# A decoder block on one core: x in two token halves from two DMA queues, VectorE's copies of x ahead of its merged weights, context transposes ahead of the gates

## What was changed

x is cut by tokens: half 0 holds tokens 0 to 31 of every batch, half 1 tokens 32 to 63. Each half comes as four transfers of 128 KB (32 partitions each), half 0 from the SyncE queue and half 1 from ScalarE's queue, ahead of its small Wg2 transfers. The four transpose jobs are ordered half by half; ScalarE and VectorE each copy one bank of each half. Wk is multiplied half by half, half 0 as soon as its two banks are copied. VectorE's merged weights move behind the squares of k. The context's two transpose jobs and their copies on ScalarE move from behind the gates to ahead of them. The later reload of x for the residual keeps its form.

```diff
--- before.py
+++ after.py
@@ -269,18 +269,21 @@
             jobs.append((kind, key, by))
 
         for n in range(4):
-            job("xt", n, by="act" if n < 2 else "dve")
-        for kind, by in (("k", "dve"), ("q", "act"), ("v", "dve")):
+            job("xt", n, by="act" if n % 2 == 0 else "dve")
+        for half in range(2):
+            for hh in range(KT):
+                job("k", hh, half, by="dve")
+        for kind, by in (("q", "act"), ("v", "dve")):
             for hh in range(KT):
                 for half in range(2):
                     job(kind, hh, half, by=by)
         for half in range(2):
             job("beta", half, by="act")
+        for n in range(2):
+            job("ctxt", n, by="act")
         for hh in range(KT):
             for half in range(2):
                 job("gate", hh, half, by="act")
-        for n in range(2):
-            job("ctxt", n, by="act")
         for n in range(4):
             job("xwvt", n, by="act")
         for n in range(3):
@@ -347,7 +350,10 @@
                     load(xn[:, half * 4 * D:(half + 1) * 4 * D].rearrange("p (i d) -> p i d", d=D),
                          flat[half * 512:(half + 1) * 512, :].rearrange("(i p) d -> p i d", p=P), "x")
 
-            load_x()
+            for bb in range(4):
+                load(xn[32 * bb:32 * bb + 32, 0:4 * D].rearrange("p (i d) -> p i d", d=D),
+                     x.rearrange("(i b) t d -> b t i d", b=4)[bb, 0:T // 2], "x0")
+
             for t, w, name in ((wk, Wk, "wk"), (wq, Wq, "wq"), (wv, Wv, "wv"), (wbeta, Wbeta, "wb"), (wg1, Wg1, "wg")):
                 load(t[:, :].rearrange("p (k n) -> p k n", k=KT), w.rearrange("(k p) n -> p k n", p=P), name)
 
@@ -443,26 +449,33 @@
 
             pe.wait_ge(sem("consts"), 2)
             for n in range(4):
-                kt_, half = n // 2, n % 2
+                half, kt_ = n // 2, n % 2
                 if kt_ == 0:
-                    pe.wait_ge(sem("ld_x"), 32)
+                    pe.wait_ge(sem("ld_x%d" % half), 64)
                 bk = open_job("xt", n)
                 for t in range(4):
                     i = half * 4 + t
                     last = nc.tensor.transpose(bank(bk, P, t * P), xn[:, i * D + kt_ * P:i * D + (kt_ + 1) * P], ident[:, :])
                 done(last)
 
-            for n in range(4):
-                wait(emptied_by(n))
-            for kind, w in (("k", wk), ("q", wq), ("v", wv)):
+            def projected(kind, w, hh, half):
+                bk = open_job(kind, hh, half)
+                for k in range(KT):
+                    last = mm(bank(bk), w[:, k * D + hh * P:k * D + (hh + 1) * P],
+                              xt[:, k * B * T + half * BANK:k * B * T + (half + 1) * BANK], start=k == 0, stop=k == KT - 1)
+                done(last)
+
+            pe.wait_ge(sem("ld_wk"), 16)
+            for half in range(2):
+                wait(emptied_by(2 * half))
+                wait(emptied_by(2 * half + 1))
+                for hh in range(KT):
+                    projected("k", wk, hh, half)
+            for kind, w in (("q", wq), ("v", wv)):
                 pe.wait_ge(sem("ld_w" + kind), 16)
                 for hh in range(KT):
                     for half in range(2):
-                        bk = open_job(kind, hh, half)
-                        for k in range(KT):
-                            last = mm(bank(bk), w[:, k * D + hh * P:k * D + (hh + 1) * P],
-                                      xt[:, k * B * T + half * BANK:k * B * T + (half + 1) * BANK], start=k == 0, stop=k == KT - 1)
-                        done(last)
+                        projected(kind, w, hh, half)
             pe.wait_ge(sem("wbg_ready"), 2 * KT)
             for half in range(2):
                 bk = open_job("beta", half)
@@ -470,13 +483,6 @@
                     last = mm(bank(bk), wbg[:, k * P:(k + 1) * P],
                               xt[:, k * B * T + half * BANK:k * B * T + (half + 1) * BANK], start=k == 0, stop=k == KT - 1)
                 done(last)
-            pe.wait_ge(sem("ld_wg2"), 16 * (H // KT))
-            pe.wait_ge(sem("bg_copied"), 2)
-            for hh in range(KT):
-                for half in range(2):
-                    bk = open_job("gate", hh, half)
-                    done(mm(bank(bk), wg2[:, hh * P:(hh + 1) * P], bgt[:, half * BANK:(half + 1) * BANK], start=True, stop=True))
-
             pe.wait_ge(sem("ld_ctx"), 32)
             for n in range(2):
                 bk = open_job("ctxt", n)
@@ -484,6 +490,13 @@
                     b = n * 8 + t
                     last = nc.tensor.transpose(bank(bk, T, t * T), ctx2[0:T, b * CD:(b + 1) * CD], ident[0:T, 0:T])
                 done(last)
+
+            pe.wait_ge(sem("ld_wg2"), 16 * (H // KT))
+            pe.wait_ge(sem("bg_copied"), 2)
+            for hh in range(KT):
+                for half in range(2):
+                    bk = open_job("gate", hh, half)
+                    done(mm(bank(bk), wg2[:, hh * P:(hh + 1) * P], bgt[:, half * BANK:(half + 1) * BANK], start=True, stop=True))
 
             pe.wait_ge(sem("ld_xwv"), 16)
             for n in range(4):
@@ -834,6 +847,9 @@
         def _(act):
             A = nc.scalar.activation
 
+            for bb in range(4):
+                act.dma_start(xn[32 * bb:32 * bb + 32, 4 * D:8 * D].rearrange("p (i d) -> p i d", d=D),
+                              x.rearrange("(i b) t d -> b t i d", b=4)[bb, T // 2:T]).then_inc(sem("ld_x1"), 16)
             act.wait_ge(sem("wg2_zero"), 1)
             for m in range(H // KT):
                 act.dma_start(wg2[m * DH + KT:m * DH + 2 * KT, :], Wg2[m * KT:(m + 1) * KT, :]).then_inc(sem("ld_wg2"), 16)
@@ -847,12 +863,12 @@
                 return n % 8
 
             def xt_view(n):
-                k, half = n // 2, n % 2
-                return xt[:, k * B * T:(k + 1) * B * T].rearrange("p (c b s) -> p b c s", c=NCH, b=B)[:, half * 8:half * 8 + 8]
-
-            for n in range(2):
+                half, k = n // 2, n % 2
+                return xt[:, k * B * T:(k + 1) * B * T].rearrange("p (c b s) -> p b c s", c=NCH, b=B)[:, :, half * 2:half * 2 + 2]
+
+            for n in range(0, 4, 2):
                 bk = job_at("xt", n)
-                emptied(A(xt_view(n), bank(bk).rearrange("p (b c s) -> p b c s", b=8, c=NCH), ACT.Copy))
+                emptied(A(xt_view(n), bank(bk).rearrange("p (b c s) -> p b c s", b=B, c=2), ACT.Copy))
 
             for hh in range(KT):
                 for half in range(2):
@@ -876,15 +892,15 @@
             for half in range(2):
                 bk = job_at("beta", half)
                 emptied(A(tmp1[:, half * BANK:(half + 1) * BANK], bank(bk), ACT.Sigmoid))
+            for n in range(2):
+                bk = job_at("ctxt", n)
+                emptied(A(ctxt[:, n * BANK:(n + 1) * BANK], bank(bk), ACT.Copy))
             act.wait_ge(sem("tmp_free"), 1)
             for hh in range(KT):
                 for half in range(2):
                     bk = job_at("gate", hh, half)
                     emptied(A(chunk_halves(tmp1, hh, half), bank(bk).rearrange("p (c w) -> p c w", c=2), ACT.Sigmoid))
 
-            for n in range(2):
-                bk = job_at("ctxt", n)
-                emptied(A(ctxt[:, n * BANK:(n + 1) * BANK], bank(bk), ACT.Copy))
             for n in range(4):
                 bk = job_at("xwvt", n)
                 emptied(A(xwvt[:, n * BANK:(n + 1) * BANK], bank(bk), ACT.Copy))
@@ -1157,6 +1173,28 @@
                 V.tensor_scalar(q[:, 0:n * w], src[:, 0:n * w], ROUND, ROUND, ALU.add, ALU.subtract).then_inc(sem(name + "q_ready"), 1)
 
 
+            for n in range(1, 4, 2):
+                bk = job_at("xt", n)
+                half, k = n // 2, n % 2
+                o = xt[:, k * B * T:(k + 1) * B * T].rearrange("p (c b s) -> p b c s", c=NCH, b=B)[:, :, half * 2:half * 2 + 2]
+                emptied(V.tensor_copy(o, bank(bk).rearrange("p (b c s) -> p b c s", b=B, c=2)))
+
+            def row_major(t, hh, half):
+                return t[:, half * 2 * CW:(half + 1) * 2 * CW].rearrange("p (c a w) -> p c a w", c=2, a=KT)[:, :, hh]
+
+
+            dve.wait_ge(sem("mask_parts"), 1)
+            V.tensor_reduce(mask_h[:, :], kb[:, 0:P].rearrange("p (j w) -> p w j", w=32), AX.X, ALU.add).then_inc(sem("masks"), 1)
+            V.tensor_reduce(tri[:, :], kb[:, P:2 * P].rearrange("p (j w) -> p w j", w=C), AX.X, ALU.add).then_inc(sem("masks"), 1)
+
+            for half in range(2):
+                for hh in range(KT):
+                    bk = job_at("k", hh, half)
+                    emptied(V.transpose(row_major(kR, hh, half), bank(bk).rearrange("p (c w) -> p c w", c=2)))
+            nk = sum(1 for j in jobs[:index_of[("k", (1, 1))] + 1] if j[2] == "dve")
+            dve.wait_ge(sem("prep_dve"), nk)
+            step(V.tensor_tensor(tmp1[:, :], kR[:, :], kR[:, :], ALU.mult))
+            V.tensor_reduce(ss[:, :], groups(tmp1[:, :], DH), AX.X, ALU.add).then_inc(sem("k_sumsq"), 1)
```

(24 more changed lines are left out.)

## The computation

```python
B, T, D = x.shape                                  # 16, 64, 256; H = 16 heads of Dh = 16
q = silu(x @ Wq).reshape(B, T, H, Dh)
k = (x @ Wk).reshape(B, T, H, Dh)
k = k * rsqrt(sum(k * k, -1, keepdims=True) + EPS)
v = (x @ Wv).reshape(B, T, H, Dh)
beta = sigmoid(x @ Wbeta) * 2.0
o, _ = chunk_ttt_linear(q, k, v, ln_w, ln_b, beta, 1.0)   # scan over 4 chunks of 16 tokens
gate = x @ Wg1 @ Wg2
og = o * sigmoid(gate.reshape(B, T, H, Dh))
```

## Where the time went without the edit

| | us |
|---|---|
| three runs | 397.21, 395.01, 396.2 (median 396.2) |
| span of the profiled execution | 394.5 |
| TensorE busy | 350.8 (89%) |
| VectorE busy | 260.5 (66%) |
| ScalarE busy | 190.8 (48%) |
| GpSimd busy | 107.4 (27%) |

### One profiled run, no edit

How to read it: one execution, slowest core, us unless ns; L and a number is a source line. 1 busy time by engine, 2 the same in 40 slices (tenths; PEclk the granted TensorE clock), 3 DMA queues, 4 the chain that set the end, 5 groups by cost and what they waited for, 6 DMA issues and landing times.

```text
span 394.5 us, 11644 instructions
## 1 busy us (share of the span) xinstructions
PE 350.8 (89%) x5106; PEld 243.8 (62%) x5110; DVE 260.5 (66%) x519; ACT 190.8 (48%) x356; POOL 107.4 (27%) x117
## 2 busy tenths in 40 slices
PE   3899997978879769699899999999999999999993
PEld 3343674534535433398688797887977879784641
DVE  0487965279899998775444574855758547386564
ACT  3042795543554425244625555555565555744320
POOL 3007296720000000000053251522615217053001
PEclk9999996999989968989999999999999999999999
DMA  8994000000220300139020010100102000000000
GB/s 249 251 325 150 2 2 4 5 3 5 72 94 5 112 2 2 22 107 208 7 56 0 27 30 15 55 0 16 55 14 55 2 15 0 15 2 0 15 1 27
DMA packets 17633, 19.99 MB, mean 51 GB/s; under 512 B 3360, under 2 KB 15024, under 8 KB 17328
## 3 DMA queue, kind: packets, MB, share of 16 engines
q1 hardware_dynamic: 17552, 19.24, 18.0%
q10 hardware_dynamic: 32, 0.02, 0.0%
HBM read 18.07 MB, written 1.18 MB: 49 GB/s over the span
## 4 chain that ended last, share of the span: by engine, by line
PE 64%; DVE 19%; ACT 7%; issue 4%; POOL 2%; DMA 1%; SPq 1%; POOLq 0%; DVEq 0%; ACTq 0%
PE ps L649 15%; PE ps L715 12%; PE ps L463 6%; PE ps L707 4%; PE ps L555 4%; PE ps L692 4%; PE ps L734 3%; PE ps L665 2%; PE ps L574 2%; PE ps L592 2%; PE ps L759 2%; DMA wg<-in_L_attn_Wg_dram 1%; PE ps L683 1%; PE ps L752 1%; PE ps L674 1%
## 5 line engine op out<-in xcount | busy, mean ns | idle before, releaser
L649 PEld LDWEIGHTS ps<-x1t,xwq 128*128 128x128 f32 x512 | 60.9, 196 | 7.8 <-issue 4.9
L649 PE MATMUL ps<-x1t,xwq 128*128 128x128 f32 x512 | 63.7, 283 | 1.8 <-ACT x1t L1055 1.8
L715 PE MATMUL ps<-mvo,cxp 128*128 128x256 f32 x256 | 58.2, 382 | 0.4 <-DVE gs L1477 0.4
L1605 POOL TENSOR_SCALAR rstd<-mv 128x1 f32<-128x1 f32 x22 | 4.8, 218 | 176.6 <-DVE mv L1419 176.6
L715 PEld LDWEIGHTS ps<-mvo,cxp 128*128 128x128 f32 x256 | 47.6, 190 | 6.6 <-issue 0.7
L555 PE MATMUL ps<-ctxt,xwk 128*128 128x512 f32 x64 | 39.9, 739 | 0.0
L1019 ACT ACTIVATE qt<-ps 128x512 f32<-128x512 f32 x32 | 19.1, 597 | 36.0 <-PE ps L649 36.0
L939 ACT ACTIVATE ksq<-ps 128x512 f32<-128x512 f32 x32 | 19.0, 593 | 30.0 <-PE ps L555 21.1
L941 ACT ACTIVATE kt<-ps,gks 128x512 f32<-128x512 f32 x32 | 21.9, 683 | 0.0
L1428 DVE TENSOR_SCALAR x<-rr,mv,rstd 128x256 f32<-128x256 f32 x16 | 6.6, 413 | 22.5 <-POOL rstd L1606 22.5
L1026 ACT ACTIVATE qsq<-ps 128x512 f32<-128x512 f32 x32 | 19.0, 593 | 4.7 <-PE ps L665 4.6
(11 more groups left out here) (224 smaller groups left out, 680.2 us busy)
## 6 DMA issues: line engine op xcount, KB each, us to landing
rkb<-kscale SPq DMA_DIRECT2D x16, 256.0 KB, 4.0
xn<-in_x_dram SPq DMA_DIRECT2D x4, 512.0 KB, 5.8
ctx<-in_ctx_dram SPq DMA_DIRECT2D x4, 512.0 KB, 8.2
xwo<-in_L_xattn_Wo_dram SPq DMA_DIRECT2D x1, 2048.0 KB, 14.1
xwq<-in_L_xattn_Wq_dram SPq DMA_DIRECT2D x4, 512.0 KB, 4.7
w1n<-in_L_ffn_w_gate_up_dram SPq DMA_DIRECT2D x1, 1408.0 KB, 8.9
xwv<-in_L_xattn_Wv_dram SPq DMA_DIRECT2D x1, 1024.0 KB, 11.8
xwk<-in_L_xattn_Wk_dram SPq DMA_DIRECT2D x1, 1024.0 KB, 16.3
```

What stands on the lines that cost most here:

```text
L649: last = mm(bank(n % 2, P, t * P), xwq[qn][:, k * BANK + t * P:k * BANK + (t + 1) * P], x1t[:, (i % 2) * D + k * P:(i % 2) * D + (k + 1) * ...
L715: last = mm(bank(6 + turn_of[("y", i, 0)] % 2, D), cxp[:, h * P:(h + 1) * P], mvo[:, h * D:(h + 1) * D], start=h == 0, stop=h == XH - 1)
```

## A guess before measuring

The prediction took the opening chain (x load, transposes, xt copies, projections, VectorE's passes, ScalarE's gate copies) as the bound; 2.7 opening + 0.9 Wk pace + 1.0 context copies = 4.6 us saved, giving 391.6 us, range 389.6 to 394.6.

## On the chip

The edit hardly moved the run time (-0.37%).

| | before | changed |
|---|---|---|
| median of 20 runs, us | 395.94 (392.94 to 397.3) | 393.86 (392.98 to 396.55) |
| ratio to the kernel before | | 0.9963 (95% interval 0.9945 to 0.9981) |
| span of the profiled execution, us | 394.5 | 391.7 |

What follows compares the result with a forecast made beforehand.

Steps and rivals of the forecast that it cites:

- the landing of x: Opening: first half of x about 1 us earlier, transposes from some 5.5 us, Wk near 9.2 instead of 11.88, 2.7 us less.
- The strongest way to a slower kernel: Load of x: 32-partition pieces land 6 us later, projections start 3 us later, time near 398.3 us; slower given 0.04.
- VectorE's order: Opening: VectorE's wait for small weights before copying xt goes; alone, projections would start near 11.0 us instead of 11.88.
- The merge costs only slack: VectorE behind the keys: merged weights, wanted only by the much later beta matmuls, cost 0.8 us of slack.
- The context copies: ScalarE before the scores: moved ahead of the gates into its wait for sgR, they take 0.98 us off the chain.
- The pace of the first matmuls: Wk group, 8.69 us against 7.03 for Wq: without the pause before it, about 0.9 of 1.66 us comes back.

## Review

### Why the prediction was wrong: x in pieces of 32 partitions came at 207 GB/s

Main cause. The change was forecast to save 4.6 us and saved 1.46 us (0.75 to 2.2 by the interval of the ratio 0.9963; the medians are 393.86 and 395.94 us). The step that failed is the landing of x. I put the first half at about 5.5 us, 1 us before the old 6.55, which took the old transfer rate for granted, and gave no time for the second half, though TensorE transposes both halves before it multiplies by Wk. The changed kernel's first transpose began at 8.00 us (7.86 in a second execution), as x moved at 207 GB/s between 3 and 7 us, where the kernel before moved 358. Wk began at 11.25 us where I had 9.2, and this takes 2.05 us off the forecast.

What shows the cause. With the old rows of x cut into eight pieces of 32 partitions on the two queues, and the rest of the kernel as before, the rate was 203 GB/s and the first transpose at 8.41 us. With all pieces of the changed kernel from one queue it was 223 GB/s, so the rate isn't the work of the second queue. With the second queue filling partitions 64 to 127 while the first filled 0 to 63, it was 273 GB/s and the first transpose began at 7.52 us. Why this order didn't give the full 358 GB/s stays open; the pieces are also smaller than the old transfers (128 KB against 512 KB), and no run separates that. The Trainium skill, page "SBUF — State Buffer", section "Door 1: The DMA port swizzle", says that partitions 0 to 31 reach 8 of 16 DMA ports, 0 to 63 still the same 8, and gives 189 GB/s for the first and 328 GB/s for all 128 at 1 MiB; the 203 to 223 and 358 GB/s here are somewhat higher, and in the same proportion (207 to 358 as 189 to 328). The same page, under "Can I just issue two DMAs to hit both halves?", says that two transfers at partitions 0 and 64 gained 6% over one; here the crossed order gained 32% over both queues in the same order (some of it weights that already followed), which isn't the same comparison, but the crossed order did help.

The low rate is not the whole of it. With all pieces from one queue, half 0 ahead of half 1, half 0 landed at 5.37 us in spite of 223 GB/s, and half 1 at 8.32; Wk began at 10.08 us. So the second queue cost half 0 its head start, since both halves came side by side, and the low rate kept half 1 late. Of the 2.05 us by which Wk missed the 9.2, 1.17 us went with the second queue and 0.88 us stayed, by one profiled execution. In time that kernel (392.26 us, ratio 0.9953, 0.9921 to 0.9985) can't be told from the changed one.

The strongest way to a slower kernel that the prediction named, pieces of 32 partitions that make x land late, was the mechanism at work. I gave it as an outside case of 6 us and put 1 us earlier into the sum; it came to 1.45 us later. The outside case was also added up wrongly: x at 12.5 us and transposes as long as before put Wk at about 16.2 us, 4.3 us later than before, and not 3.

VectorE's order: right in kind. The wait for the small weights ahead of the xt copies is gone. With this and the context part, but x loaded as before, Wk began at 11.56 us with x at 6.89, and the kernel took 393.1 us (ratio 0.9967, 0.9932 to 1.0003). The token halves as built added nothing to that which the times can show.

The merge costs only slack: wrong. VectorE's merge of the small weights now stands ahead of its scale of w1, which releases two GpSimd multiplications, and so these reach further into VectorE's scaling of k. Clear of GpSimd that operation took 2.29 us. Before, GpSimd's second multiplication ran to 37.09 us against a start of the scaling at 35.92, an overlap of 1.17 us, and the scaling took 3.31; in the changed kernel it ran to 35.35 against 33.63, an overlap of 1.72 us, and the scaling took 3.87. Two kernels with the old loads of x and the context part, which differ only in the place of the merge, show it alone: 3.31 against 3.87 us, and 22.55 against 23.10 us from the end of Wv to the first scores matmul. So 0.55 us came back onto the chain. With the merge moved behind the scale of w1, a VectorE copy of 0.22 us stood 4.92 us until GpSimd's multiplication ended. The page "SBUF — State Buffer" of the Trainium skill, section "SBUF: two separate sides", calls the port pair of VectorE and GpSimd an exclusive lock held for the whole instruction, the other fully blocked; it says so of VectorE operations with two SBUF inputs, against a GpSimd operation that reads SBUF, and of those in a 2-port mode. The traces of the scaling, which has two SBUF inputs, agree to 0.15 us.

The context copies: right. They leave ScalarE's stretch ahead of the scores: moved alone, 23.53 us from the end of Wv to the first scores matmul became 22.55, and moved back in the changed kernel 23.10 became 24.09. That is the forecast 0.98 us; in the change 0.43 us of it is left after VectorE's 0.55.

The pace of the first matmuls: not shown. I expected 0.9 us back from the vanished pause between transposes and Wk, and the first profiled executions of the two kernels show 1.66 (8.69 against 7.03 us), but this is in part luck. With the old opening the 16 matmuls by Wk took 8.69, 9.09, 7.11 and 8.83 us in four executions, and with the changed one 7.03 and 7.98 in two of the same kernel; with a pause of 1.02 us they took 7.10. When TensorE leaves its half pace differs from execution to execution, between some time before its first Wk matmul and about 17.4 us. Over eleven executions of all kernels the average was 8.28 us with a pause and 7.60 us without, so some of the 0.9 us may have come; so few don't settle it.

The sum as measured: 0.63 us at the start of Wk, 0.98 us of context copies, less 0.55 us of VectorE, makes 1.06 us, and a second pair of executions gives 1.08 us. The 4.6 us of the forecast less the 2.05 us at the start of Wk, the 0.55 us of VectorE and the unsettled 0.9 us is 1.1 us, the same. The interval of the measured 1.46 us (0.75 to 2.2) holds it, and the rest is within the pace of the first matmuls and the scatter behind. From the first scores matmul to the end two executions of the kernel before took 336.7 and 336.7 us, and two of the changed kernel 336.6 and 335.0, so that one profiled pair (2.8 us apart here) overstates or hides an effect of this size.

### What to carry to other kernels

Before a load is cut so that work can start on its first part, check what partitions each piece fills: here pieces of 32 partitions came at 42% less (207 against 358 GB/s) and took back the whole head start. Check also what moves beside the first part: from one queue, ahead of the second half, the first half landed at 5.37 us, and beside it from two queues at 8.00. And check what the engine has to do before it can use the first part; here the transposes of the second half stood in between. Work moved on an engine "into slack" also delays what it releases: follow the release to the engine that shares a port with yours. And a difference of 1 to 2 us between two profiled executions should be split by stage and looked for in a second execution before it is given a cause.

### What the runs showed of the hardware

- The DMA engines' busy share didn't show the low rate: 1.12 at 207 GB/s and 1.06 at 358 GB/s.
- Under a GpSimd multiplication of two SBUF operands two small VectorE copies from SBUF to SBUF stood until it ended (4.92 us instead of 0.22, 2.41 us instead of 0.17), and the scaling of k, with two SBUF inputs, took 3.87 or 3.31 us instead of 2.29, by about the length of the overlap. Not every VectorE operation does: VectorE's transposes out of PSUM took 0.72 us and its reciprocal 0.91 us, whether GpSimd was multiplying or not.
- TensorE ran its first matmuls at half pace (0.86 us a step instead of 0.43) in some executions up to 17.4 us and in others not at all from the first Wk matmul on, with the column of the granted clock at 1.00 throughout.
